# Which token lies in which partition: consecutive tokens spread over the partitions, or eight consecutive tokens in each

**Trace summary.** One profiled execution on the slowest core, in us unless ns is written; L12 is line 12 of the kernel. 1 busy time (PEld: TensorE's weight loads), 2 busy tenths in 40 slices (PEclk: granted clock), 3 DMA queues, 4 the chain that ended last, 5 costly groups with the idle time before them and its releaser, 6 DMA issues. The chain is left out here.

```text
span 1692.5 us, 31275 instructions
## 1 busy us (share of the span) xinstructions
PE 1099.7 (65%) x11083; PEld 1004.3 (59%) x11083; DVE 1103.8 (65%) x2450; ACT 1045.6 (62%) x1456; POOL 886.1 (52%) x694
## 2 busy tenths in 40 slices
PE   4677777731487672227777767777663169999960
PEld 3677677631376561127676667776663159999960
DVE  5689888762254441777989999999996224333424
ACT  5567766621365451059989999999981156666630
POOL 1011655686377776210312376776788626666660
PEclk9889977965699996558988898988886579999985
DMA  7654442112465550822221222322311355555528
GB/s 220 248 182 148 160 148 79 57 44 107 123 181 162 160 154 22 239 100 64 88 102 64 87 90 93 110 88 87 96 61 42 112 168 163 163 167 170 166 67 268
DMA packets 166122, 213.69 MB, mean 126 GB/s; under 512 B 29812, under 2 KB 121102, under 8 KB 164944
## 3 DMA queue, kind: packets, MB, share of 16 engines
q1 hardware_dynamic: 147792, 175.99, 33.8%
q0 software_dynamic: 18176, 35.72, 6.1%
HBM read 156.71 MB, written 58.56 MB: 127 GB/s over the span
## 5 line engine op out<-in xcount | busy, mean ns | idle before, releaser
L474 POOL DMA_INDIRECT y_dram<-f_ys,f_Xb x312 | 339.1, 1087 | 180.7 <-DVE f_ys L495 97.1
L1629 ACT ACTIVATE g_near<-g_s_row,g_steep 128x1024 fp8e4<-128x1024 f32 x400 | 420.9, 1138 | 17.0 <-issue 11.7
L185 POOL DMA_INDIRECT xs_dram<-r_row,r_pos x256 | 323.4, 1263 | 122.7 <-issue 77.2
L1573 PE MATMUL g_bp<-g_G,g_near 128*128 128x102 bf16 x4096 | 237.6, 228 | 151.1 <-DVE g_near L1439 151.0
L1573 PEld LDWEIGHTS g_bp<-g_G,g_near 128*128 128x128 fp8e4 x4096 | 229.7, 110 | 163.5 <-issue 163.3
L541 PEld LDWEIGHTS f_ops<-f_w,f_g 128*128 128x128 f32 x1872 | 239.9, 192 | 14.5 <-ACT f_g L577 0.7
L541 PE MATMUL f_ops<-f_w,f_g 128*128 128x128 f32 x1872 | 247.3, 275 | 0.1
L577 ACT ACTIVATE f_g<-f_hps,f_ex 128x512 f32<-128x512 f32 x234 | 160.8, 688 | 91.4 <-PE f_hps L533 91.1
L914 PE MATMUL attout<-V,Pt 128*128 128x129 f32 x1024 | 147.5, 305 | 28.4 <-DVE Pt L749 28.4
L1439 DVE TENSOR_TENSOR g_near<-g_near,g_mask 128x2048 uint32<-128x2048 uint32 x64 | 154.5, 2414 | 5.5 <-ACT g_near L1629 2.8
L914 PEld LDWEIGHTS attout<-V,Pt 128*128 128x128 f32 x1024 | 138.4, 217 | 29.7 <-DVE Pt L749 29.7
(11 more groups left out here) (237 smaller groups left out, 2107.3 us busy)
## 6 DMA issues: line engine op xcount, KB each, us to landing
raw<-in_adj SPq DMA_DIRECT2D x64, 512.0 KB, 6.2
g_s_row<-rows_dram SPq DMA_DIRECT2D x64, 512.0 KB, 3.8
f_Xb<-xs_dram SPq DMA_DIRECT2D x78, 288.0 KB, 3.0
f_w<-in_L_ffn_W SPq DMA_DIRECT2D x78, 256.0 KB
f_w<-in_L_ffn_W SPq DMA_DIRECT2D x78, 128.0 KB
mask_dram<-mask SPq DMA_DIRECT2D x16, 512.0 KB, 3.7
g_near<-y_dram SPq DMA_DIRECT2D x8, 1024.0 KB, 7.6
g_mask<-mask_dram SPq DMA_DIRECT2D x8, 1024.0 KB, 6.5
```

The costliest lines, as they stand in the source:

```text
L185: pool.indirect_dma_start(rows_d, bass.IndirectOffsetOnAxis(ap=pos[:, c % 2, k, t:t + 1], axis=0), row[:, c % RB, k, t, :], None, bounds_c ...
L474: pool.indirect_dma_start(y_d.rearrange("n k d -> (n k) d"), bass.IndirectOffsetOnAxis(ap=Xb[:, i % XB, r, D:D + 1].bitcast(U32), axis=0), ...
L1573: ins = pe.matmul(bp[h % 2][:, t // 4, (t % 4) * 6 * C:(t % 4 + 1) * 6 * C], near[:, k % 3, j, t * P:(t + 1) * P], G[:, s, j, h, :, :], st ...
L1629: ins = act.activation(near[:, k % 3, j, :], s_row[:, k % 3, :], ACT.Relu, scale=STEEP, bias=steep[:, s, j, h:h + 1], saturate=False)
```

**Old kernel.**

| what | us |
|---|---|
| median of three runs | 1700.94 |
| lowest, highest | 1699.75, 1702.79 |
| the profiled execution | 1694.58 |
| its span (first to last instruction) | 1692.5 |
| PE, DVE, ACT, POOL busy | 1099.7, 1103.8, 1045.6, 886.1 |

**Computes.**

```python
x = x + _L0_gnn_ref(_layernorm(x), adj, L0_gnn_W, L0_gnn_a)   # softmax over relu(f_src[i] + f_dst[j]) where adj > 0
x = x + _L0_ffn_ref(_layernorm(x), ...)                       # 8 experts, best 2 per token, hidden 256
x = x + _L1_gnn_ref(_layernorm(x), adj, L1_gnn_W, L1_gnn_a)   # 8 heads, leaky relu, adj == 0 masked
x = x + _L1_ffn_ref(_layernorm(x), ...)                       # 8 experts, best 2 per token, hidden 512
return x                                                      # 8 x 1024 x 128
```

**Patch.** Tokens 8p to 8p+7 of a batch now lie in partition p: token 8p + t is in partition p of tile t. x and the result then move in pieces of 4 KB, and the experts' outputs in pieces of 8 KB, instead of 512 bytes and 1 KB. A tile of adj holds rows t, 8+t, 16+t and so on: its pieces stay 4 KB long, one row each, but lie 32 KB apart where they lay side by side. Since the columns of adj have to come in the order of the tokens too, block j of a tile is no longer 128 columns side by side but the columns j, 8+j, 16+j and so on, a step of eight bf16 elements, 16 bytes, in `clip`. The ids start from another iota. No instruction is added, removed or moved on any engine.

```diff
@@ router
-        pool.iota(idi[:, :, :], pattern=[[1, 2], [2 * P, NT]], base=0, channel_multiplier=2).then_inc(s_c, 1)
+        pool.iota(idi[:, :, :], pattern=[[1, 2], [2, NT]], base=0, channel_multiplier=2 * NT).then_inc(s_c, 1)
@@ phase_blocks, the tail (and the same load in phase_gat1)
-                sp.dma_start(yb[:, b % 2, :, :, :], y_d[b * N:(b + 1) * N, :, :].rearrange("(t p) k d -> p t k d", p=P)).then_inc(s_yl[b % 2], 16)
+                sp.dma_start(yb[:, b % 2, :, :, :], y_d[b * N:(b + 1) * N, :, :].rearrange("(p t) k d -> p t k d", t=NT)).then_inc(s_yl[b % 2], 16)
-                    sp.dma_start(K["out"][:, (b - 1) * NT:b * NT, :], x_sb[:, (b - 1) * NT:b * NT, :]).then_inc(s_out, 16)
+                    sp.dma_start(K["out"][:, b - 1, :, :], x_sb[:, (b - 1) * NT:b * NT, :]).then_inc(s_out, 16)
@@ phase_gat0
-    x_v = x_dram.rearrange("b (t p) d -> p (b t) d", p=P)
-    adj_v = adj.rearrange("b (t p) j -> b t p j", p=P)
+    x_v = x_dram.rearrange("b (p t) d -> p b t d", t=NT)
+    adj_v = adj.rearrange("b (p t) j -> b t p j", t=NT)
-            sp.dma_start(x_sb[:, NT:B * NT, :], x_v[:, NT:B * NT, :]).then_inc(s_xr, 16)
+            sp.dma_start(x_sb[:, NT:B * NT, :].rearrange("p (b t) d -> p b t d", t=NT), x_v[:, 1:B, :, :]).then_inc(s_xr, 16)
-                    ins = pe.transpose(adjT[t % 2][:, j, :], clip[:, t, j * P:(j + 1) * P], identb[:, :])
+                    ins = pe.transpose(adjT[t % 2][:, j, :], clip[:, t, :].rearrange("p (q j) -> p j q", j=NT)[:, j, :], identb[:, :])
```

More of the change, by code:

```diff
@@ L459, in _ @@
                 wait(sp, s_add, 2 * (b - 1))
-                sp.dma_start(yb[:, b % 2, :, :, :], y_d[b * N:(b + 1) * N, :, :].rearrange("(t p) k d -> p t k d", p=P)).then_inc(s_yl[b % 2], 16)
+                sp.dma_start(yb[:, b % 2, :, :, :], y_d[b * N:(b + 1) * N, :, :].rearrange("(p t) k d -> p t k d", t=NT)).then_inc(s_yl[b % 2], 16)
                 if b:
                     sp.wait_ge(s_add, 2 * b)
-                    sp.dma_start(K["out"][:, (b - 1) * NT:b * NT, :], x_sb[:, (b - 1) * NT:b * NT, :]).then_inc(s_out, 16)
+                    sp.dma_start(K["out"][:, b - 1, :, :], x_sb[:, (b - 1) * NT:b * NT, :]).then_inc(s_out, 16)
             if last:
                 sp.wait_ge(s_add, 2 * B)
-                sp.dma_start(K["out"][:, (B - 1) * NT:B * NT, :], x_sb[:, (B - 1) * NT:B * NT, :]).then_inc(s_out, 16)
+                sp.dma_start(K["out"][:, B - 1, :, :], x_sb[:, (B - 1) * NT:B * NT, :]).then_inc(s_out, 16)
                 sp.wait_ge(s_out, 16 * B)
@@ L668, in load @@
                     sp.dma_start(raw[:, t, :], adj_v[bass.ds(c, 1), t, :, :].rearrange("o p j -> (o p) j")).then_inc(s_raw[t], 16)
-            sp.dma_start(x_sb[:, 0:NT, :], x_v[:, 0:NT, :]).then_inc(s_x0, 16)
+            sp.dma_start(x_sb[:, 0:NT, :], x_v[:, 0, :, :]).then_inc(s_x0, 16)
             sp.dma_start(Wext[:, 0:D], W).then_inc(s_w, 16)
@@ L1733, in build @@
         K["tab"] = keep("tab", [P, 2, NB], I32)
-        K["out"] = out.rearrange("b (t p) d -> p (b t) d", p=P)
+        K["out"] = out.rearrange("b (p t) d -> p b t d", t=NT)
         K["rmax"] = bass.bass_isa.ReduceOp.max
```

**Effect.** Run time went down by 0.6%.

The changed kernel takes 1690.15 us (median of 19 runs, 1682.0 to 1697.6); the kernel before, timed beside it, 1702.48 (19 runs, 1691.2 to 1709.1). The ratio is 0.994, with a 95% interval of 0.992 to 0.9961: some **10 us faster** (6.6 to 13.6). The forecast was 1698.6, from a sum of -2.3. So the direction of the sum was right, and its size was a quarter of what came.

What follows compares the result with a forecast made beforehand. In the first attention DVE was fullest but waited for ACT, with two transpose groups per step on the path; SP's queue paced the start. Terms -4.0 - 3.8 - 0.5 + 6.0 = -2.3 took 1700.94 to 1698.6 us, range 1689 to 1712.

Steps and rivals of the forecast that it cites:

- Start, -4.0: Start of the first attention: x moves at 410 GB/s instead of 290, and everything queued behind comes earlier; 4.0 us faster.
- the rival on adj: Start: adj rows 32 KB apart read at 290 GB/s, 4.3 us more, total 1702.6 us; chance 0.07.
- the lower bound: Start: no gain at all, if small transfers set the gap between x and adj.
- the upper bound of 10 us: Start: SP's queue is freed early and everything behind moves up, 10 us gained, total 1692.6; rival's chance 0.07.
- Tail, -3.8: Tail: loads and stores at 410 GB/s shorten buffer turns, first load and last store; 3.8 us faster.
- the bounds of 2 to 6: Tail gain: 2 us if only stores gain, 6 if the two buffers also stop queueing behind each other.
- The working by turns: Tail: store, load and adds take 6.4 us instead of 7.2 per buffer turn; 3.5 turns give 2.9 us.
- Second start, -0.5: Start of the second attention: a small transfer behind two 1 MB loads comes sooner, 5.1 us instead of 5.7.
- Transposes, +6.0: First attention: stepped weight loads cost +0.4 us a group at the upper clock, 0.2 at the lower; 6.0 us slower.
- DVE's price for an element: DVE's stepped read costs 0.75 ns more per element; for PE's transposes, an upper bound of 0.77 us per eight loads.
- the free load: First attention: the stepped weight load costs nothing, so the transposes' cost disappears, total 1692.6 us; chance 0.28.
- PE as the bound: First attention: stepped loads cost 0.77 us a group, 24.7 us together, and PE sets the pace; total 1717.3, chance 0.18.

Runs made afterwards that it cites:

- x_only: Kernel before with only the loads of x in 4 KB pieces; 1699.88 us against 1701.30, ratio 0.9981.
- adj_rows_only: Kernel before with only the rows of adj in the new order, 32 KB apart; 1702.37 us against 1701.30, ratio 1.001.
- late_params: Changed kernel with five parameter transfers and their store moved behind the first two mask stores; 1682.69 us against 1700.86 for the kernel before, ratio 0.9906.
- nine: Kernel before with nine transposes per tile instead of eight, the last block done twice; 1692.74 us against 1700.86, ratio 0.9956.
- twice: Kernel before with every group of transposes done twice, 16 per tile; 1702.06 us, ratio 1.0015 against the kernel before.
- the halves: Kernel before with the change for the experts' outputs alone, 1695.29 us, or for all else, 1693.99 us, against 1702.56.
- step_only: Kernel before with only the stepped transposes, reading every eighth column; 1693.12 us, ratio 0.9963 against the kernel before.

**Why the prediction was right or wrong.**

1. **Start, -4.0: right for x, too much for the whole change.** The rate of x was right (410 for 290). ACT's wait was forecast to end 4 us earlier; with x alone it does (53.48 in `x_only`, 57.24 before), although the small transfers stand in the gap there too. In the changed kernel the rows of adj, 32 KB apart, take a part of it back (55.28), and the second diagonal gains 1.8 us on average. That is in no term of the prediction: the rival on adj looked for rows that are slow by themselves, and `adj_rows_only` shows that they aren't; they are slower only beside the long x. It is paid once, in the first 12 us. The small transfers, which were the reason for the lower bound, keep the upper bound of 10 us out of reach instead: that gain is real, but to be had only by moving them (`late_params`, 10.1 us from 68.0 to 57.9). The Trainium skill, "DMA: Bandwidth & Descriptors", section "Why small descriptors are slow (HBM only)", led to a gain of 1.7 us for x; the rates here give 3.7, so the measurement decides against the estimate.

2. **Tail, -3.8: right in kind, somewhat small.** It gave 5.0 (47.6 to 42.6, the mean of the first three kernels with both; 41.6 in `late_params`), inside the bounds of 2 to 6. The working by turns fits the turn that it was made from, 6.4 us from store to adds, and the mean turn gained a little more. That loads and stores seem to give more together than apart is what the upper bound supposed.

3. **Second start, -0.5:** 1.5 us, in all four kernels that have the long loads (9.5 to 9.7 before, 8.0 to 8.2). The direction was right, the size a third. A slip is part of it: two loads of 1.05 MB at 360 are 5.8 us and not 5.7, so the term should have been -0.7. Where the other 0.8 us come from stays open.

4. **Transposes, +6.0: this step failed, twice.** First its size: the middle between 0 and DVE's price for an element was taken, +0.4 us a group, and PE pays 0.07 to 0.10 at the upper clock and 0.03 at the lower. DVE's rows were the wrong neighbour: that another engine pays for a stepped read says little of a weight load. Summed over the steps it is at most about 1 us. Here the Trainium skill, "Advanced Engine Details and Errata", section "SBUF Cachelines", is right that a line for each column costs something, and the traces give the size. Second, its sign: I had held the clock as given, a level that each group just has. But in these runs the granted clock goes with what PE does. Kernels with a slightly longer group lose up to 1 us to it and get 2.5 back in the last step (1.5 in `nine`), and their runs have a high mean clock in 39 of 61 cases, against 25 of 84.

The sum of the parts as the traces show them: start -1.8, price of the step +1.0, last step -2.5, second start -1.5, tail -5.0, together **-9.8**, beside -10.2 measured. An agreement as close as that is in part luck, since the interval of the result is 3.5 us to either side and each part is read from a few executions. Luck, too, is that the prediction's first three terms come out right in sum: they are -8.3 on record and -8.3 in the traces, because the start was 2.2 too much and the other two together 2.2 too little. Nearly the whole miss of the forecast is the fourth term, +6.0 for what was -1.5.

The forecast by its own bounds was 1694 to 1704. The range of 1689 to 1712 holds the measured 1690.15 only because it was drawn wide enough for a rival. Of the rivals, the free load (1692.6) came nearest. PE as the bound was wrong by its price of 0.77 us a group. Its sum also counts five groups in the step after the mask's store, 3.9 us, where the fourth term counts four. `twice`, which adds 0.45 us a group at the upper level and more at the lower, is only 2.6 us slower.

What stays open: which clock an execution is granted in the steps 4 to 7, and so whether they take 162 us, 173 or a time between. The kernel before shows 165 and 172 in two executions of one program. By the clocks of the runs the longer group makes a short time likelier, and yet the profiled execution of the changed kernel has a long one. The sum above uses equal patterns, so whatever the odds bring comes on top of it, and the interval of the result is too wide to tell. It is probably for this reason that the halves, `step_only` and `nine` read 3 to 6 us faster than their stages at equal clocks make them, but that is argued and not shown.

**What to carry to other kernels.**

Where one engine's clock moves with its load, a price worked out from instruction times is only half of the answer: compare stages at the same granted clock first, then ask what the edit does to the clock, and time a kernel with a little useless work as a control. A transfer that gets faster frees its queue for what stands next in it, so look at that before counting the gain: here five small parameter transfers stood ahead of the load and the store that mattered, and moving them gave some 6 us more where the whole change gave 10. And profile the kernel before twice: its two executions differ by 10 us here, as much as the change is worth.

**What the runs showed of the hardware.**

- A weight load of 128 columns that reads every eighth bf16 element costs little: 0.61 to 0.64 us for eight against 0.54 at 2.4 GHz, 0.56 with every fourth, and 0.96 to 0.99 in all cases at 1.2 GHz.
- One useless transpose added to each group of eight, 64 in all, made a kernel of 1701 us 7.5 us faster (4.8 to 10.2), and its mean granted clock was 0.826 or more in 10 of 12 runs, against 7 of the 23 beside it; 512 of them left the time where it was, between 0.5 us faster and 5.4 slower.
- Over the runs of one unchanged program, the mean granted clock and the time go together: 1695.7 us at 0.826 and above, 1703.9 at 0.820 and below.
- From 7.5 to 11 us, rows of 4 KB that lie 32 KB apart moved at 345 to 398 GB/s where rows side by side had 386 to 433. Beside a load of x in pieces of 4 KB instead of 512 bytes it was 263 to 357, and 334 to 404 with rows side by side.
- Five transfers of small pieces, issued while 3.67 MB of x were still moving, held SP's queue from 17.37 to 30.43 us. Issued as x came to its end, in the kernel before, they held it from 28.99 to 33.19.
